# Queries held in PSUM and a new instruction order in the second attention of a two-layer block

## Chip, cores and metric

The kernel runs on one core of a Trainium2 chip. The metric is the device time of one execution in microseconds (us), lower is better. Engines: TensorE (PE in the profile, its weight loads PEld), VectorE (DVE), ScalarE (ACT), GpSimd (POOL), and SyncE (SP), which here only issues transfers. Each runs its own queue in order and waits on semaphores.

## The reference

Two layers of attention and feed-forward over x of 2 x 1024 tokens by 512, in fp32. The part around the change is the second layer's attention:

```python
qkv = jax.nn.silu(hidden_states @ qkv_w.T)          # 32 heads of 128, q, k and v
def step(kv, blk):                                  # over blocks of tokens
    cq, ck, cv = blk
    scores = jnp.einsum('bhnd,bhmd->bhnm', cq, ck) * diag_decay
    intra = jnp.einsum('bhnm,bhmd->bhnd', scores, cv)
    inter = jnp.einsum('bhnd,bhde->bhne', cq * q_decay, kv)
    kv_next = kv * block_decay + jnp.einsum('bhnd,bhne->bhde', ck * k_decay, cv)
    return (kv_next, intra + inter)
...
normed = norm_w * xf * rsqrt(mean(xf * xf) + EPS)   # over all heads
gate = jax.nn.sigmoid(hidden_states @ gate_w.T)
return gate * normed @ out_w.T
```

Its feed-forward (relu squared, a latent expert product weighted by a top-2 sum, a layer norm) is computed in the stage before it in the kernel, as both read the same normalised x.

## The kernel before

Each matrix product is made of 16-bit parts: an operand becomes `hi` (f16) and `lo` (the bf16 rest), and three matmuls stand for one (`passes`). So each tensor that TensorE reads passes ScalarE (hi) and VectorE or GpSimd (lo = value - hi).

The stage `phase_attn1` runs 64 iterations, i = 2 x head + batch b, and a last one that only drains. Iteration i projects head and batch i, attends for a = i - 1 and multiplies the gated result of o = i - 2 with the output weights. One iteration holds:
- two units of projection: UA (queries and keys) and UB (gate and values). A unit of 1024 tokens is a 2 x 2 block product made with seven half-size products instead of eight, with sums of blocks (Strassen's scheme in Winograd's form). They are A11, A12, S1 to S4 and A22, 6 matmuls of 512 columns each. A11 starts a bank "X"; ScalarE copies it out (FIRST); S2 is added onto X and copied (MIDDLE); S3 is added and copied (LAST); A22 is added, which is one quarter of the result (second keys, second values). A12 in bank "Y" plus FIRST is C11; S1 in bank "Z" plus LAST is C22; S4 onto Z plus MIDDLE is C12: VectorE's `sum_up`.
- scores and state updates and attention for a (128-column matmuls), masks, running states, squares for the later norm, and gating.
- eight output tiles for o, each added into y in SBUF by `add_out`.

PSUM has eight banks: 0, 1, 2 for X, Y, Z of both units, 3 scores, 4 updates, 5 and 7 attention, 6 and 7 output tiles. The order in each engine's queue is written out by hand in its `iteration` (GpSimd and SyncE: `even` and `odd`). GpSimd makes the lo parts of keys, decayed keys, values and weights, the sums of weight blocks (`HeadWeights.sums`) for the next unit, and adds ScalarE's squares (one buffer `sq`) into `ssum`. SyncE loads weights and decay rows and turns keys and values by transposing transfers (`turn_keys`, `turn_values`). One weight stage `w_stage` serves UA and UB in turn: load, `sums`, `act_hi` (ScalarE), `lo_part` (GpSimd).

The queries are summed, passed through Silu, split (`queries_hi`, `queries_lo`), multiplied by the decay row in place (`scaled_queries`) and split again, all in the SBUF tensor `q_f`. In `phase_norm1_ffn1` the last token block's norm is left over (`act_tail`, `dve_tail_factors`, `dve_tail_rows`) and runs at the head of `phase_attn1`, before iteration 0.

## Time and profile before

| | us |
|---|---|
| median of 3 runs | 2615.2 (2613.68 to 2618.0) |
| the profiled execution, its own time | 2614.34 |
| its span, first to last instruction | 2612.5 |
| mean granted TensorE clock | 0.985 of full |
| second attention, from 599.5 on | 2013 |

The profile gives each engine's busy time, the chain of work followed back from the last instruction, groups of instructions by line of the kernel, timelines and windows. Times inside it are from the span's start. In its names `bank` is PSUM, `region` the SBUF area with `q_f`, `k_f` and `v_f`, `x_sb` holds states and gated values, `y_sum` is y. `L1840` is the matmul of a projection product, `L1832` all others. `<-` in brackets names what ended an idle stretch.

### The profile page before, as it was taken

To read this page: it belongs to the slowest core of one execution; us is meant where nothing else is said; L and a number is where in the kernel's file an instruction comes from. 1 tells how busy PE (TensorE), PEld (TensorE's weight loads), DVE (VectorE), ACT (ScalarE), POOL (GpSimd) and SP (SyncE) were. 2 spreads that over 40 slices of the span, in tenths; PEclk is the share of its full clock that TensorE was granted. 3 is DMA by queue.
4 is the path that set the end of the run, shared out by engine and by line. 5 is a ranking of instruction groups with operands and counts; after the bars stand their busy time and mean duration, and the time that the engine had idled before them with its cause. 6 is when DMAs were issued, how large, how long until landed. Compare 5 with 4: busy or idle time off the path is not lost.

```text
span 2612.5 us, 50034 instructions
## 1 busy us (share of the span) xinstructions
PE 2412.5 (92%) x15564; PEld 1260.0 (48%) x15564; DVE 1913.5 (73%) x3023; ACT 1469.3 (56%) x2479; POOL 1641.6 (63%) x1312
## 2 busy tenths in 40 slices
PE   7999989997999999999999999999999999999996
PEld 3444444443554455554545554555445455555553
DVE  8666744445777778777777787787777778777777
ACT  6334422124666666666666666666666666666663
POOL 3344425556767666677666676777667677667664
PEclk9999999999999999999999999999999999999998
DMA  8000100101222222222222222222222222222233
GB/s 253 13 25 22 28 21 1 40 16 54 61 58 63 59 57 63 56 55 59 59 60 59 55 55 55 63 60 61 60 63 55 63 56 55 59 59 61 58 80 113
DMA packets 347492, 151.17 MB, mean 58 GB/s; under 512 B 296096, under 2 KB 317600, under 8 KB 346944
## 3 DMA queue, kind: packets, MB, share of 16 engines
q1 hardware_dynamic: 345344, 146.52, 22.8%
q10 hardware_dynamic: 2112, 4.19, 0.5%
q8 instruction: 19, 0.31, 0.0%
q14 instruction: 17, 0.14, 0.0%
HBM read 75.13 MB, written 8.40 MB: 32 GB/s over the span
## 4 chain that ended last, share of the span: by engine, by line
PE 26%; DVE 24%; issue 14%; POOL 7%; ACT 4%; DVEq 1%; POOLq 0%; ACTq 0%
PE bank L1840 17%; PE bank L1832 8%; DVE x_sb L1703 5%; DVE region L1666 4%; DVE y_sum L1726 4%; DVE region L1662 3%; DVE x_sb L1690 2%; DVE x_sb L1709 2%; DVE region L1673 2%; ACT region L1517 2%; POOL x_sb L1416 2%; POOL v_lo L1410 1%; POOL w_stage L828 1%; ACT region L1486 1%; DVE bank L1685 1%
## 5 line engine op out<-in xcount | busy, mean ns | idle before, releaser
L1840 PE MATMUL bank<-xnT_hi,w_hi 128*128 128x512 f16 x1024 | 390.3, 381 | 46.4 <-ACT region L1486 38.7
L1726 DVE TENSOR_TENSOR y_sum<-bank,y_sum 128x512 f32<-128x512 f32 x512 | 336.6, 683 | 88.6 <-PE bank L1832 88.5
L1840 PE MATMUL bank<-xnT_lo,w_hi 128*128 128x512 bf16 x1024 | 389.4, 380 | 0.0
L1840 PE MATMUL bank<-xnT_hi,w_lo 128*128 128x512 f16 x1024 | 389.4, 380 | 0.0
L1393 POOL TENSOR_TENSOR region<-region 128x512 bf16<-128x512 f32 x128 | 176.5, 1379 | 327.2 <-ACT region L1512 327.2
L1840 PE MATMUL bank<-xsum_hi,w_hi 128*128 128x512 f16 x768 | 295.1, 384 | 81.8 <-ACT region L1486 81.8
L1832 PE MATMUL bank<-ow_hi,x_sb 128*128 128x512 f16 x1024 | 351.6, 384 | 4.1 <-DVE x_sb L1720 3.5
L838 POOL TENSOR_TENSOR w_lo<-w_stage,w_hi 128x1792 bf16<-128x1792 f32 x64 | 230.0, 3594 | 118.8 <-ACT w_hi L834 118.7
L1840 PE MATMUL bank<-xsum_hi,w_lo 128*128 128x512 f16 x768 | 295.1, 384 | 0.0
L1840 PE MATMUL bank<-xsum_lo,w_hi 128*128 128x512 bf16 x768 | 295.1, 384 | 0.0
L1405 POOL TENSOR_TENSOR region<-region 128x512 bf16<-128x512 f32 x128 | 193.0, 1508 | 80.1 <-ACT region L1517 80.1
L1662 DVE TENSOR_TENSOR region<-bank,region 128x512 f32<-128x512 f32 x256 | 175.5, 685 | 51.6 <-PE bank L1840 46.0
L1400 POOL TENSOR_TENSOR region<-region,k_decay 128x512 f32<-128x512 f32 x128 | 204.8, 1600 | 11.3 <-POOL region L1393 10.7
L1486 ACT ACTIVATE region<-bank 128x512 f32<-128x512 f32 x256 | 151.3, 591 | 98.2 <-PE bank L1840 97.0
L1715 DVE SCALAR_TENSOR_TENSOR bank<-gate,bank 128x512 f32<-128x512 f32 x128 | 89.1, 696 | 150.0 <-ACT region L1550 150.0
L1666 DVE TENSOR_TENSOR region<-region 128x512 bf16<-128x512 f32 x128 | 197.3, 1541 | 0.0
L1832 PE MATMUL bank<-ow_lo,x_sb 128*128 128x512 bf16 x512 | 196.1, 383 | 0.0
L1410 POOL TENSOR_TENSOR v_lo<-region,v_hi 128x512 bf16<-128x512 f32 x128 | 152.0, 1187 | 55.7 <-ACT v_hi L1536 55.7
L1840 PEld LDWEIGHTS bank<-xnT_hi,w_hi 128*128 128x128 f16 x1024 | 100.2, 98 | 176.4 <-ACT region L1486 70.7
L1490 ACT ACTIVATE region<-region 128x512 f32<-128x512 f32 x128 | 80.2, 626 | 164.8 <-DVE region L1662 164.8
L1416 POOL TENSOR_TENSOR x_sb<-x_sb,region 128x512 f32<-128x512 f32 x128 | 162.1, 1266 | 15.9 <-ACT region L1550 15.9
L1545 ACT ACTIVATE x_sb<-x_sb 128x512 f16<-128x512 f32 (+1 forms) x128 | 73.2, 572 | 171.7 <-DVE x_sb L1703 171.7
(258 smaller groups left out, 5858.2 us busy)
## 6 DMA issues: line engine op xcount, KB each, us to landing
w_stage<-proj_w_dram SPq DMA_DIRECT2D x128, 256.0 KB, 2.8
ow_stage<-out_w_dram SPq DMA_DIRECT2D x32, 256.5 KB, 2.7
w_stage<-w_dram SPq DMA_DIRECT2D x24, 224.0 KB, 2.6
x_spill<-x_sb SPq DMA_DIRECT2D x4, 1024.0 KB, 3.9
x_sb<-x_dram SPq DMA_DIRECT2D x3, 1024.0 KB, 11.2
region<-gate_q_dram SPq DMA_DIRECT2D x5, 512.0 KB, 10.2
region<-up_q_dram SPq DMA_DIRECT2D x5, 512.0 KB, 9.3
region<-down_q_dram SPq DMA_DIRECT2D x5, 512.0 KB, 4.4
```

Source lines behind the costliest of these rows:

```text
L838: self.nc.gpsimd.tensor_tensor(self.lo[:, u], self.stage[:], self.hi[:, u], ALU.subtract).then_inc(self.done[u], 1)
L1393: nc.gpsimd.tensor_tensor(k_lo[:, b, half(n)], k_f[:, half(n)], k_hi[:, b, half(n)], ALU.subtract).then_inc(k_lo_done, 1)
L1400: nc.gpsimd.tensor_tensor(chunks4(k_f[:, half(n)]), chunks4(k_f[:, half(n)]), k_decay[:].unsqueeze(1).broadcast_to([P, CPH, CH]), ALU.mult ...
L1405: nc.gpsimd.tensor_tensor(kd_lo[:, half(n)], k_f[:, half(n)], kd_hi[:, half(n)], ALU.subtract).then_inc(kd_lo_done, 1)
L1410: nc.gpsimd.tensor_tensor(v_lo[:, half(n)], v_f[:, half(n)], v_hi[:, half(n)], ALU.subtract).then_inc(v_lo_done, 1)
L1416: nc.gpsimd.tensor_tensor(ssum[:, cols], ssum[:, cols], sq, ALU.add).then_inc(ss_done, 1)
L1486: nc.scalar.activation(dst, bank[X_BANK[u]][:], ACT.Copy).then_inc(copy_done, 1)
L1662: nc.vector.tensor_tensor(dst, src, dst, ALU.add).then_inc(add_done, 1)
L1666: nc.vector.tensor_tensor(q_lo[:, b, half(n)], q_f[:, half(n)], q_hi[:, b, half(n)], ALU.subtract).then_inc(q_lo_done, 1)
L1726: nc.vector.tensor_tensor(yt, bank[C_BANK[n % 2]][:], yt, ALU.add).then_inc(y_done, 1)
L1832: mm = nc.tensor.matmul(out, w, a, start=start and n == 0, stop=stop and n == len(pairs) - 1)
L1840: mm = nc.tensor.matmul(out[:], w, a, start=n == 0 and not onto, stop=n == len(pairs) - 1, skip_group_check=onto)
```

## The change

- The queries stay in PSUM: `sum_up` for C11 and C12 of UA writes the sum into its own bank (Y or Z), and Silu, both splits and the decay product read and write that bank. `q_f` only holds the two copies.
- Banks alternate with the batch: X is one bank for both units of an iteration (0, then 1), Y and Z take the others, so that a bank with queries is next written by A12 or S1 of UB.
- The order of all five queues changes. TensorE puts scores, updates and single output tiles between the products; ScalarE's Tanh of the gates and its last values_hi move to the next iteration; `decayed_keys_lo` and the turn of the second key half too; both `hw.sums` come first in GpSimd's half; output tile 7 is added before tile 6.
- In the feed-forward stage `hw.sums` of UA runs after block 0 instead of 1, and ScalarE instead of GpSimd makes its hi part. In `phase_attn1` ScalarE makes UB's hi part first; the last block's norm is spread over iteration 0.

The diff, cut; of the orders (`even`, `odd`, `iteration`) the new lines with their context are shown, as the old ones stand above.

```diff
             block_of_tokens(0)
+            hw.sums(pool, UA, 0, pool_turns)
             block_of_tokens(1)
-            hw.sums(pool, UA, 0, pool_turns)
-            pool.wait_ge(hw.summed, 4)
-            nc.gpsimd.tensor_copy(hw.hi[:, UA], hw.stage[:]).then_inc(hw.hi_done[UA], 1)
             hw.lo_part(pool, UA, 0, pool_turns)
...
+    X_BANK, Y_BANK, Z_BANK = ((0, 0), (1, 1)), ((2, 1), (2, 0)), ((1, 2), (0, 2))
...
+    ISSUED = (A11, A12, S2, S3, S1, A22, S4), (A11, S2, S1, S3, A22, A12, S4)
...
             def even(i, h, after=True, more=True):
                 if after:
-                    for n in range(2):
-                        turn_values(i - 1, 1, n)
+                    turn_values(i - 1, 1, 1)
+                    turn_keys(i - 1, 1)
                 if more:
                     hold(sp, hw.done[UB], h + 1, sp_turns)
                     hw.load_unit(sp, UA, h + 1)
-                for n in range(2):
-                    turn_keys(i, n)
+                turn_keys(i, 0)
                 if after:
                     hold(sp, pm_done, 2 * i, sp_turns)
                     hold(sp, st_done, NST * i, sp_turns)
                     load_decay(h)
+                turn_values(i, 0, 0)
             def odd(i, h, more=True):
-                for n in range(2):
-                    turn_values(i - 1, 0, n)
+                turn_values(i - 1, 0, 1)
+                turn_keys(i - 1, 1)
                 if more:
                     hold(sp, hw.done[UA], h + 2, sp_turns)
                     hw.load_unit(sp, UB, h + 1)
-                for n in range(2):
-                    turn_keys(i, n)
-                if more:
                     hold(sp, qd_done, 2 * (i + 1), sp_turns)
                     hold(sp, kd_done, 2 * (i + 1), sp_turns)
                     load_row_decays(h + 1)
+                turn_keys(i, 0)
+                if more:
                     hold(sp, hw.done[OW], h + 1, sp_turns)
                     hw.load_out(sp, h + 1)
+                turn_values(i, 1, 0)
...
+            def even(i, h, after=True):
+                if after:
+                    hw.sums(pool, UB, h, pool_turns)
                     values_lo(i - 1, 1)
+                    decayed_keys_lo(i - 1, 1)
                 hw.lo_part(pool, UB, h, pool_turns)
                 keys_lo(i, 0, 0)
                 decayed_keys(i, 0, h)
+                if after:
+                    squares(i - 2, 0, 1)
                 keys_lo(i, 0, 1)
+                decayed_keys(i, 1, h)
+                decayed_keys_lo(i, 0)
+                if after:
+                    squares(i - 1, 1, 0)
+                values_lo(i, 0)
+            def odd(i, h, before=True, more=True):
                 if more:
                     hw.sums(pool, UA, h + 1, pool_turns)
                 values_lo(i - 1, 1)
+                decayed_keys_lo(i - 1, 1)
+                hw.scale_out(pool, h, pool_turns)
+                keys_lo(i, 1, 0)
+                decayed_keys(i, 0, h)
                 if before:
                     squares(i - 2, 1, 1)
                 if more:
                     hw.lo_part(pool, UA, h + 1, pool_turns)
+                keys_lo(i, 1, 1)
+                decayed_keys(i, 1, h)
                 decayed_keys_lo(i, 0)
                 hw.lo_out(pool, h, pool_turns)
+                squares(i - 1, 0, 0)
                 values_lo(i, 0)
...
+            def queries(i, b, n):
                 act.wait_ge(add_done, adds(i, UA, (C12, C11)[n]))
-                nc.scalar.activation(q_f[:, half(n)], q_f[:, half(n)], ACT.Silu).then_inc(act_done, 1)
+                nc.scalar.activation(q_bank(b, n), q_bank(b, n), ACT.Silu).then_inc(act_done, 1)
...
             def iteration(i, b, h, project=True, attend=True, after=True, before=True, more=True):
+                a, first = i - 1, project and not after
                 if before:
                     squares(a - 1, 1)
+                if project:
+                    copy_out(i, b, UA, FIRST, q_f[:, half(1)])
+                if first:
+                    act_tail_sqrt(act, NBLK - 1)
+                if after:
+                    values_hi(i - 1, 1)
+                if before:
+                    gated_hi(a - 1, 1)
+                if project:
+                    queries(i, b, 1)
+                    copy_out(i, b, UA, MIDDLE, q_f[:, half(0)])
+                    queries_hi(i, b, 1)
+                    if b == 0 and after:
+                        hw.act_hi(act, UB, h)
+                    wait(act, kd_lo_done, 2 * i - 1)
+                    copy_out(i, b, UA, LAST, k_f[:, half(0)])
+                if first:
+                    act_tail_rows(act, NBLK - 1)
+                if after:
+                    gates(i - 1, 1 - b, 1)
+                if attend:
+                    scores_hi(a, 0)
+                if project:
+                    scaled_queries_hi(i, b, 1)
+                    keys(i, b, 0)
+                    keys(i, b, 1)
+                    keys_hi(i, b, 0)
                 if after:
                     gates(i - 1, 1 - b, 0)
                 if project:
                     if b == 1 and more:
+                        act.wait_ge(prod_done, prod(i, UA, S4))
                         hw.act_hi(act, UA, h + 1)
+                    wait(act, g_done, 2 * i - 2)
+                    copy_out(i, b, UB, FIRST, gate[:, b, half(1)])
+                    queries(i, b, 0)
                     queries_hi(i, b, 0)
                 if attend:
+                    states_hi(a, 0)
+                if project:
+                    copy_out(i, b, UB, MIDDLE, gate[:, b, half(0)])
+                    keys_hi(i, b, 1)
+                if attend:
                     scores_hi(a, 1)
                 if project:
                     decayed_keys_hi(i, 0)
+                    scaled_queries_hi(i, b, 0)
+                    wait(act, v_lo_done, 2 * i - 1)
+                    copy_out(i, b, UB, LAST, v_f[:, half(0)])
                 if attend:
                     states_hi(a, 1)
+                if project and b == 1:
+                    wait(act, c_done, NOUT * (i - 1))
+                    hw.act_hi_out(act, h)
                 if attend:
                     squares(a, 0)
                 if project:
+                    values(i, b, 0)
+                    decayed_keys_hi(i, 1)
+                    values(i, b, 1)
                 if attend:
                     gated_hi(a, 0)
+                if project:
+                    values_hi(i, 0)
...
-            act_tail(act, NBLK - 1)
+            hw.act_hi(act, UB, 0)
             iteration(0, 0, 0, attend=False, after=False, before=False)
...
+                src = bank[(Y_BANK if n == C11 else Z_BANK)[b][u]][:]
+                dst = src if u == UA and n != C22 else joined
+                nc.vector.tensor_tensor(dst, src, joined, ALU.add).then_inc(add_done, 1)
+            def q_bank(b, n):
+                return bank[(Y_BANK if n else Z_BANK)[b][UA]][:]
             def queries_lo(i, b, n):
-                dve.wait_ge(qk_hi_done, fours(i, (Q0, Q1)[n]))
-                nc.vector.tensor_tensor(q_lo[:, b, half(n)], q_f[:, half(n)], q_hi[:, b, half(n)],
+                dve.wait_ge(qk_hi_done, q_of(i, n))
+                nc.vector.tensor_tensor(q_lo[:, b, half(n)], q_bank(b, n), q_hi[:, b, half(n)],
                                         ALU.subtract).then_inc(q_lo_done, 1)
...
                 if before:
                     gated_lo(a - 1, 0)
                     gated(a - 1, b, 1)
+                if project:
+                    sum_up(i, b, UA, C11, q_f[:, half(1)])
+                if before:
                     gated_lo(a - 1, 1)
                     add_out(o, b, 0)
                 if attend:
                     mask_scores(a, 0, attend_head)
+                if before:
+                    add_out(o, b, 1)
+                if project:
+                    queries_lo(i, b, 1)
+                    scaled_queries(i, b, 1, h)
+                    sum_up(i, b, UA, C22, k_f[:, half(0)])
+                if attend:
+                    states(a, 0)
                 if before:
                     add_out(o, b, 2)
+                    add_out(o, b, 3)
                 if attend:
                     scores_lo(a, 0)
+                if project:
+                    scaled_queries_lo(i, b, 1)
+                    sum_up(i, b, UA, C12, q_f[:, half(0)])
+                if first:
+                    dve_tail_rows(dve, NBLK - 1, range(2))
                 if before:
                     add_out(o, b, 4)
                     add_out(o, b, 5)
                 if attend:
+                    mask_scores(a, 1, attend_head)
                 if project:
                     queries_lo(i, b, 0)
                 if attend:
+                    states_lo(a, 0)
+                if project:
+                    scaled_queries(i, b, 0, h)
+                if attend:
                     states(a, 1)
+                    scores_lo(a, 1)
+                if project:
+                    scaled_queries_lo(i, b, 0)
+                if first:
+                    dve_tail_rows(dve, NBLK - 1, range(2, TPB))
+                if project:
+                    sum_up(i, b, UB, C22, v_f[:, half(0)])
                 if attend:
                     states_lo(a, 1)
+                if before:
+                    add_out(o, b, 7)
+                if attend:
+                    gated(a, ab, 0)
+                if project:
+                    sum_up(i, b, UB, C11, gate[:, b, half(1)])
+                    sum_up(i, b, UB, C12, gate[:, b, half(0)])
                 if before:
                     add_out(o, b, 6)
...
-            dve_tail_rows(dve, NBLK - 1)
             iteration(0, 0, 0, attend=False, before=False)
...
                 if b == 0:
                     pe.wait_ge(hw.done[u], h + 1)
-                if u == UA:
                     wait(pe, add_done, adds(i - 1, UB, C11))
                 else:
                     pe.wait_ge(act_done, acts(i, K1))
+                product(bank[X_BANK[b][u]], u, b, A11).then_inc(prod_done, 1)
...
+            def product_2(i, b, u):
+                if u == UA:
+                    wait(pe, add_done, adds(i - 1, UB, C12))
+                else:
+                    pe.wait_ge(qd_lo_done, 2 * i + 2)
+                product(bank[Y_BANK[b][u]], u, b, A12).then_inc(prod_done, 1)
+            def product_5(i, b, u):
+                if u == UB:
+                    pe.wait_ge(qd_lo_done, 2 * i + 1)
+                elif not (isinstance(i, int) and i == 0):
+                    pe.wait_ge(act_done, acts(i - 1, V1))
+                product(bank[Z_BANK[b][u]], u, b, S1).then_inc(prod_done, 1)
...
-                    wait(pe, y_done, Y0 + NOUT * a)
+                    wait(pe, y_done, Y0 + NOUT * a - 1)
...
-                pe.wait_ge(y_done, Y0 + NOUT * o + n - 1)
+                pe.wait_ge(y_done, Y0 + NOUT * o + max(n - 1, 0))
...
             def iteration(i, b, h, project=True, attend=True, out=True):
                 a, o, ab, before = i - 1, i - 2, 1 - b, h - 1
                 if project:
                     product_1(i, b, UA, h)
+                    product_2(i, b, UA)
+                if out:
+                    output(o, 0, before)
+                if project:
                     product_6(i, b, UA)
                 if attend:
                     scores(a, ab, 0)
                 if out:
+                    output(o, 1, before)
+                if project:
+                    product_7(i, b, UA)
+                if out:
+                    output(o, 2, before)
+                if project:
+                    product_5(i, b, UA)
+                if attend:
+                    update(a, ab, 0)
                 if project:
                     product_4(i, b, UA)
+                if out:
+                    output(o, 3, before)
+                if project:
                     product_3(i, b, UA)
+                if out:
+                    output(o, 4, before)
+                if project:
                     product_1(i, b, UB, h)
                 if attend:
                     scores(a, ab, 1)
+                if out:
+                    output(o, 5, before)
+                if attend:
+                    update(a, ab, 1)
+                if project:
+                    product_6(i, b, UB)
                     product_5(i, b, UB)
                 if out:
+                    output(o, 6, before)
+                if project:
                     product_7(i, b, UB)
                 if out:
+                    output(o, 7, before)
                 if attend:
                     attention(a, ab, 0)
                 if project:
+                    product_4(i, b, UB)
+                    product_2(i, b, UB)
                     product_3(i, b, UB)
                 if attend:
                     attention(a, ab, 1)
```

## Rows read from the trace of the kernel before

**Rows 1.** The page, part 1: busy us (share of the span) xinstructions.
```profile
PE 2412.5 (92%) x15564; PEld 1260.0 (48%) x15564; DVE 1913.5 (73%) x3023; ACT 1469.3 (56%) x2479; POOL 1641.6 (63%) x1312
```

**Rows 2.** Windows by stage: length, busy us of each engine, PEclk, DMA.
```profile
599.50:661.40 61.90, 47.96 (x262) 23.23 (x262) 35.83 (x58) 37.20 (x62) 44.03 (x31) 0.92 0.24 65
...
661.40:2564.60 1903.20, 1789.52 (x12274) 961.79 (x12273) 1486.87 (x2294) 1209.61 (x2076) 1316.34 (x986) 0.99 0.25 59
...
2564.60:2612.50 47.90, 24.52 (x170) 14.33 (x170) 32.56 (x61) 13.12 (x22) 14.77 (x13) 0.73 0.42 141
```

**Rows 3.** Timeline of PE: start, us, form, [idle before <-releaser].
```profile
660.75 0.38 PE L1840 MATMUL bank<-xnT_hi,w_hi 128*128 128x512 f16 x1
...
1437.71 0.83 PE L1832 MATMUL bank<-region 128*128 128x128 f16 x12
...
1454.17 0.39 PE L1840 MATMUL bank<-xnT_hi,w_hi 128*128 128x512 f16 x1 [0.83 <-ACT region L1486]
...
1459.61 0.39 PE L1840 MATMUL bank<-xnT_hi,w_hi 128*128 128x512 f16 x1 [0.17 <-DVE gate L1662]
...
1464.93 0.39 PE L1840 MATMUL bank<-xsum_hi,w_hi 128*128 128x512 f16 x1 [2.56 <-ACT region L1486]
...
2563.15 0.33 PE L1832 MATMUL bank<-region,x_sb 128*128 128x128 f16 x3
```

**Rows 4.** The chain that ended last: A12 and S3 of UA in three heads.
```profile
1283.01 2.59 PE bank L1840 x12
...
1345.54 2.59 PE bank L1840 x12
...
1406.61 2.59 PE bank L1840 x12
```

**Rows 5.** Timeline of GpSimd and ScalarE ahead of the longest gap.
```profile
1461.97 1.27 POOL L1416 TENSOR_TENSOR x_sb<-x_sb,region 128x512 f32<-128x512 f32 x1
...
1463.27 0.60 ACT L1550 ACTIVATE region<-bank 128x512 f32<-128x512 f32 x1 [3.68 <-POOL x_sb L1416]
...
1464.28 0.59 ACT L1486 ACTIVATE region<-bank 128x512 f32<-128x512 f32 x1
```

**Rows 6.** Windows: a stretch behind the longest gap, in a fourth head.
```profile
1341.00:1343.00 2.00, 1.70 (x5) 0.59 (x6) 0.76 (x2) 0.73 (x2) 0.94 (x1) 0.50 0.63 128
```

**Rows 7.** Groups by form, one head from 1345.6: busy us, mean ns, idle before.
```profile
L1666 DVE TENSOR_TENSOR region<-region 128x512 bf16<-128x512 f32 x4 | 6.3, 1569 | 0.0
...
L1685 DVE TENSOR_TENSOR bank<-bank,decay 128x512 f32<-128x512 f32 x4 | 2.8, 692 | 2.6 <-PE bank L1832 2.6
...
L1405 POOL TENSOR_TENSOR region<-region 128x512 bf16<-128x512 f32 x4 | 6.1, 1516 | 2.3 <-ACT region L1517 2.3
...
L834 ACT ACTIVATE w_hi<-w_stage 128x1792 f16<-128x1792 f32 x3 | 5.1, 1691 | 0.1
...
L838 POOL TENSOR_TENSOR w_lo<-w_stage,w_hi 128x1792 bf16<-128x1792 f32 x2 | 7.2, 3596 | 4.5 <-ACT w_hi L834 4.5
...
L825 POOL TENSOR_TENSOR w_stage<-w_stage 128x256 f32<-128x256 f32 x2 | 1.5, 728 | 0.0
```

**Rows 8.** DMA issues: bytes if any, median us from issue to landing.
```profile
kT_lo<-region SPq DMA_TRANSPOSE x128, 2.5
```

**Rows 9.** Timeline, iterations 0 and 1: norm rows on ScalarE, zeroes on GpSimd.
```profile
602.88 2.93 ACT L973 ACTIVATE y_sum<-y_sum,y_small 128x512 f32<-128x512 f32 x4 [1.23 <-DVE y_small L168]
...
630.58 6.96 POOL L1462 MEMSET y_sum<- 128x4096 f32 x2
```

**Rows 10.** Timeline where feed-forward block 1 follows block 0.
```profile
412.22 1.15 POOL L897 TENSOR_TENSOR xnT_lo<-y_sum,xnT_hi 128x512 bf16<-128x512 f32 x1
...
415.51 0.21 ACT L970 ACTIVATE y_small<-y_small 128x4 f32<-128x4 f32 x1 [11.87 <-DVE y_small L149]
...
426.34 0.69 DVE L1102 TENSOR_SCALAR y_sum<-bank 128x512 f32<-128x512 f32 x1 [0.28 <-PE bank L1142]
...
426.87 0.62 POOL L1025 TENSOR_SCALAR h_hi<-y_sum 128x512 f16<-128x512 f32 x1 [13.49 <-ACT y_sum L1058]
```

More of the change, by code:

```diff
@@ L982, in dve_tail_factors, with dve_tail_rows @@
         norm_factors(nc, dve, ystep, c + 2 * TPB, small, mv, TPB, ysd, j + 1)
-    def dve_tail_rows(dve, j):
-        for i in range(TPB):
+    def dve_tail_rows(dve, j, tiles=range(TPB)):
+        for i in tiles:
             n = TPB * j + i + 1
@@ L1458, in _ @@
             nc.gpsimd.memset(ssum[:], 0.0).then_inc(pool_set, 1)
-            even(0, 0, attend=False)
+            even(0, 0, after=False)
             pool.wait_ge(x1_done, NT)
@@ L1730, in iteration @@
                 a, o, ab = i - 1, i - 2, 1 - b
+                first = project and not attend
                 attend_head = h if b else (h - 1 if h is not None else HEADS - 1)
@@ L1995, in _ @@
             sum_squares(0)
-            outputs(NIT - 1, range(4), HEADS - 1)
+            for n in range(4):
+                output(NIT - 1, n, HEADS - 1)
             sum_squares(1)
-            outputs(NIT - 1, range(4, NOUT), HEADS - 1)
+            for n in range(4, NOUT):
+                output(NIT - 1, n, HEADS - 1)
 def decay_tables():
```

226 lines of the change are left out of this document (66 added, 160 removed).

## The prediction

> **What bounds the kernel now.** I read the busy shares first: TensorE is busy 92% of the span and VectorE 73% [rows 1]. The stages come next: the second attention takes 2013 of the 2612.5 us; its 62 full iterations (a head is two) run from TensorE's first product at 660.75 to its last attention group at 2563.3, 1902.6 us, with VectorE at 24.0, ScalarE at 19.5 and GpSimd at 21.2 us per iteration [rows 2, 3]. The chain that ended last gives the period: 61.07 us per head, and every fourth head 62.53 [rows 4]. The idle time in front of TensorE's instructions says where it goes: four gaps in a head, 0.17 twice, 0.83 and 2.56 [rows 3]. A matmul's end is modelled 0.38 us after its start while the next starts 0.216 after it, so each gap costs its bracket and 0.16 more: 0.33 + 0.99 + 0.33 + 2.72 = 4.37 us. TensorE's own queue is thus 61.07 - 4.37 = 56.7 us a head, 28.3 an iteration. It checks with its parts: 108 matmuls of 512 columns at 0.216 (12 take 2.59 [rows 4]) and 90 of 128 columns at 0.0555 ((0.83 - 0.22)/11 [rows 3]) are 28.3.
>
> The longest gap is no lack of an engine but an order: GpSimd's squares end at 1463.23, ScalarE's squares start at 1463.27, and only behind them comes the copy of 1464.28 for which TensorE's next product waits until 1464.93 [rows 3, 5]. GpSimd's squares stand last in its half of the order, behind weights, sums and values. The gap of 0.83 is the same thing in small: the copy of UB's S3 stands behind states and decayed keys on ScalarE. The fourth-head surcharge, 62.53 - 61.07 = 1.46 us, is the clock: after that idle stretch the granted clock stood at 0.50, the 1.2 GHz level [rows 6].
>
> **Queries in PSUM.** No instruction is added or dropped; four kinds change operands. In SBUF, VectorE's queries_lo takes 1569 ns beside GpSimd, though 128x512 work with a PSUM operand takes 692 [rows 7]. Two of them per iteration: 2 x (1.57 - 0.69) = 1.8 us, so VectorE falls from 24.0 to 22.2 at most. None of this is on TensorE's path by itself; it buys slack. The bounds are 0 and 1.8 us of VectorE's time per iteration, and I take the second, as the mask over scores already reads and writes a bank in place at that price.
>
> A rule of the Trainium skill speaks against this part: VectorE: DVE Perf Modes, "Rules for kernel authors", advises copying PSUM to SBUF first when many operations follow. By the cycle table of the same page (120 against 58 fixed cycles) six operations would be 0.4 us dearer per iteration, an estimate from that page; the trace has the mask at 692 ns and shows no such surcharge beside the additions of the shape. Even with it VectorE would stay at 22.6.
>
> **The new order, walked through.** Let t = 0 be the start of A11 of unit UA; a product takes 1.29, an output tile 0.65, scores 0.67, updates 0.67 and 0.50, attention 1.17 and 1.33. Without stalls the products of UA start at 0 (A11), 1.29 (A12), 3.23 (S2), 5.84 (S3), 7.78 (S1), 9.74 (A22), 11.68 (S4), those of UB at 13.62 (A11), 16.73 (S2), 18.02 (S1), 19.96 (S3), 23.07 (A22), 24.36 (A12), 25.65 (S4); the end is 28.3. A reader of a finished group starts about 0.20 after TensorE's next start, a copy takes 0.60 [rows 5] and TensorE resumes 0.05 after it: 0.85 in all. Then:
> - S2, S3 and A22 of UA wait for copies ready at 2.14, 5.37 and 7.98: slack 1.1, 0.47, 1.8. Those of UB at 15.8, 18.9, 22.1: slack 1.0, 1.1, 1.0. The new order has other work of TensorE between every such pair, and ScalarE's queue has each copy in front of what waits for VectorE.
> - S4 of UA waits for VectorE's C22 (after S1, so 9.27 + 0.69 = 9.95): slack 1.7. A11 of UB waits for ScalarE's second keys, 11.85: slack 1.8.
> - Banks: query bank 2 must be free at 18.0 and VectorE is done with it at 13.8; query bank 0 or 1 at 24.4, done at 22.5 (VectorE works back to back from 16.4, its queue 21.2 long by my count); the last sums end at 26.5 and 27.8, needed at 28.3 and 29.6.
> - Updates: the second half of the keys is turned an iteration later, behind the values in SyncE's queue. GpSimd ends it at 5.8, then SyncE has four transposes, 2.5 each from issue to landing [rows 8]: one after the other they would land at 15.8, and the update is at 16.2; issued ahead of each other's landing they have some 4 of slack.
> - GpSimd: at row prices the odd iteration runs sums of weights 2.9 (four of 0.73), the weights' low part 3.6 from 16.6 (ScalarE's high part, 1.7, waits for S4 and ends at 14.9), keys, outputs, squares until 27.1 [rows 7]. The next ScalarE squares want them at 28.5, so the wait that cost 2.72 is gone with 1.4 to spare; with every key instruction at its contended price (GpSimd's 1.5 to 1.7) still 0.4.
>
> So each of the 62 iterations should take 28.3: 62 x 28.3 = 1754.6 against 1902.6, **-148.0 us**. That includes the clock surcharges, as no long gap is left. Lower price of what remains: 0. Upper, if the nearest old pair gap stays (0.33 to 0.99): 1 us per iteration, +62.
>
> **Before it, iterations 0 and 1.** They run 599.6 to 660.75 now, 61.2 us for 41.2 of work [rows 2, 3]. UB's high part moves ahead of iteration 0, and the last block's norm goes between ScalarE's and VectorE's pieces. Walked as above with nothing on TensorE but the 18.1 us of products, iteration 0 gets small stalls (1.5, as the copy for S3 stands behind the first Silu, whose sum waits for the norm's factors; 1.3 behind four norm rows of 0.73 on ScalarE [rows 9]; 0.9 twice where nothing lies between product and copy; 0.7 behind VectorE's norm rows) and ends at 623.0. In iteration 1 GpSimd fills y for 6.96 us [rows 9], now ahead of weight sums (2.9), values_lo and decayed_keys_lo(0, 1) (1.2 each): from 625.2 to 637.5. ScalarE's second keys wait for that, and they were wanted at 633. That costs 4.6, the late transposes 2.6 more, and it ends at 653.6: **-7**. Bounds: 0, and -20 if TensorE never stopped (41.2 us of work); the stalls named make more than -12 unlikely.
>
> **In the feed-forward.** ScalarE now makes UA's high part after block 0 and waits for GpSimd's sums: 413.4 + 2.9 = 416.3, and 1.7 more to 418.0, where the square root started at 415.51. VectorE reaches block 1's ReLU as much later, and there it waits only 0.28 for TensorE, so TensorE has no cover: **+2.6** [rows 10]. Bounds 0 to 4. GpSimd's dropped cast was hidden; its 2.9 us earlier sums are covered by its 13.5 us of waiting before block 1's first h_hi, which stays within it.
>
> **Drain.** From 2563.3, 49.2 us. The last update needs keys turned late, some 9 to 12 us after 2563.3, and stands behind six output tiles and two groups of scores that VectorE paces; the second attention group waits for seven sums, not eight. I put 0 (-2 to +2).
>
> **Sum.** 2612.5 - 148.0 - 7 + 2.6 = 2460.1 us of span. The profiled run was timed 2614.3, 1.8 above its span, and the median of the runs shown is 2615.2, 0.9 above that: 2460.1 + 1.8 + 0.9 = 2463 us.
>
> **Rivals.**
> - *Small stalls stay* (20%). For: S3's slack is 0.47, and my walk lets every engine start at its earliest. Against: a late step has to eat the slack first. 0.2 to 0.8 us per iteration: 2475 to 2512.
> - *The gap moves* (12%). One stall per head of the old size comes back at another wait, most likely in ScalarE's queue, where over thirty instructions wait in order for three engines; the old order has such a stall in the trace: 2 us or more per head, 2525 to 2600.
> - *Slower* (6%): GpSimd's squares come late. ScalarE's squares now head its iteration, ahead of the copy for S2. If GpSimd's odd iteration, whose low part of the weights waits for ScalarE, which waits for S4, ran over 28.5 us, TensorE would idle every head. It decides once that idling exceeds the 4.8 us a head that the change frees (148.0/31), so GpSimd would need 5 to 6 us more than its 27.1; its whole queue of 21.2 per iteration with stretches of free time speaks against it. 2625 to 2680.
> - *No change* (1%): VectorE being the bound. At 22.2 of 28.3 it is not.
> - *Gapless* (61%): 2452 to 2475.
>
> **Chances and range.** The measurement tells 0.2%, 5 us, from no change. Faster: 61 + 20 + 12 = 93%; within it 1%; slower 6%. The range goes from 2450 (-12 at the start, 0 in the feed-forward, -2 in the drain, 2451) to 2515, the end of the small-stall case; 0.81 lies within.
>
> **What would show it.** Right: a period near 56.7 per head, TensorE's gaps in a full head under 0.5 us in sum, no window at 1.2 GHz between iterations 2 and 63, queries_lo at 0.69, ScalarE's squares no longer released by GpSimd. Wrong: a gap in front of S3 of UA or a UB product named for a ScalarE copy (small stalls); ScalarE's squares waiting for GpSimd (slower); key transposes landing after 16 us of the iteration; a stretch at 1.2 GHz under full load.

## The result and the profile after

The kernel after takes 2466.4 us (median of 4 runs, 2463.4 to 2468.1), the kernel before 2614.7 beside it: a ratio of 0.9429 (0.9417 to 0.9440). The prediction said 2463 and a range of 2450 to 2515. The number is close, but two of its terms were off by 6 us each and in opposite directions, so the sum is the least informative part of it. The profiled execution has a span of 2461.2 us, which divides like this:

| stretch of TensorE | before | after | measured | predicted |
|---|---|---|---|---|
| start to the first product of iteration 0 | 599.6 | 596.0 | -3.6 | +2.6 |
| iterations 0 and 1 | 61.2 | 60.7 | -0.5 | -7 |
| the 62 full iterations | 1902.6 | 1756.8 | -145.8 | -148.0 |
| drain | 49.2 | 47.7 | -1.5 | 0 |
| span | 2612.5 | 2461.2 | -151.3 | -152.4 |

The page's first part, after; it answers to [rows 1] (some records of matmuls are missing, 15265 of 15564, so TensorE's busy time is a little low):

```profile
PE 2357.1 (96%) x15265; PEld 1262.0 (51%) x15564; DVE 1783.3 (72%) x3023; ACT 1446.7 (59%) x2480; POOL 1521.0 (62%) x1311
```

The windows of the last three stretches (length; busy PE, PEld, DVE, ACT, POOL; granted clock, DMA), against [rows 2]:

```profile
595.97:656.69 60.72, 45.88 (x254) 21.74 (x259) 38.65 (x58) 34.90 (x60) 39.17 (x28) 0.94 0.25 63
656.69:2413.46 1756.77, 1743.71 (x12031) 966.73 (x12276) 1355.63 (x2294) 1186.80 (x2076) 1201.12 (x987) 1.00 0.27 64
2413.46:2461.20 47.74, 20.63 (x171) 12.48 (x170) 33.18 (x63) 14.09 (x24) 15.86 (x13) 0.85 0.44 148
```

VectorE fell from 24.0 to 1355.6/62 = 21.9 us per iteration (forecast 22.2), and the clock is 1.00 through all 62. The chain that ended last, three heads of it, against [rows 4]:

```profile
1308.56 2.59 PE bank L1881 x12
...
1365.23 2.59 PE bank L1881 x12
...
1421.90 2.59 PE bank L1881 x12
```

The period is 56.67 in every head, with no fourth-head surcharge; (2385.29 - 685.19)/30 is 56.67 too. In the timeline of TensorE from 656.69 to 2413.46 no idle time stands in brackets. The gaps of [rows 3] are gone; those that are left lie in iterations 0 and 1 and in the feed-forward:

```profile
428.19 0.39 PE L1144 MATMUL bank<-xnT_hi,region 128*128 x1 [2.28 <-DVE y_sum L1104]
...
488.31 0.39 PE L1144 MATMUL bank<-xnT_hi,region 128*128 x1 [1.50 <-DVE y_sum L1104]
...
595.97 0.38 PE L1881 MATMUL bank<-xnT_hi,w_hi 128*128 128x512 f16 x1 [1.78 <-PEq L1002]
...
603.92 0.61 PE L1881 MATMUL bank<-xsum_hi,w_hi 128*128 128x512 f16 x1 [3.90 <-ACT region L1500]
...
623.57 0.39 PE L1881 MATMUL bank<-xnT_hi,w_hi 128*128 128x512 f16 x1 [1.83 <-DVE region L1693]
...
639.67 0.39 PE L1881 MATMUL bank<-xnT_hi,w_hi 128*128 128x512 f16 x1 [2.74 <-ACT region L1525]
...
644.21 0.28 PE L1873 MATMUL bank<-x_sb,kT_hi 128*128 128x128 f16 x2 [2.41 <-DMA kT_lo<-region]
```

The groups by form of one head from 1400, against [rows 7]:

```profile
L1414 POOL TENSOR_TENSOR region<-region,k_decay 128x512 f32<-128x512 f32 x4 | 5.1, 1277 | 0.7 <-POOL region L1407 0.5 <-ACT region L1515 0.2
...
L1419 POOL TENSOR_TENSOR region<-region 128x512 bf16<-128x512 f32 x4 | 4.6, 1160 | 0.0
...
L1700 DVE TENSOR_TENSOR region<-bank,region 128x512 bf16<-128x512 f32 x4 | 2.7, 680 | 0.0
```

queries_lo (L1700) went from 1569 to 680 ns, and GpSimd's operations fell with it: decayed_keys_lo from 1516 to 1160.

### The profile page after: what moved, and what is told of

It reads as the page before. It is cut to its first block, busy times and chain, and to the rows that moved or that the text cites. A ratio compares the mean times of both kernels' runs of the same rounds, so it can differ in the third digit from the quotient of the medians.

```text
span 2461.2 us, 49712 instructions
## 1 busy us (share of the span) xinstructions
PE 2357.1 (96%) x15265; PEld 1262.0 (51%) x15564; DVE 1783.3 (72%) x3023; ACT 1446.7 (59%) x2480; POOL 1521.0 (62%) x1311
## 4 chain that ended last, share of the span: by engine, by line
PE 72%; DVE 2%; issue 1%; ACT 1%; POOL 0%; SPq 0%; DMA 0%; DVEq 0%
PE bank L1881 46%; PE bank L1873 26%; POOL y_sum L1476 0%; DVE y_sum L1760 0%; DVE y_sum L991 0%; DVE y_sum L1866 0%; DVE y_small L160 0%; ACT y_sum L975 0%; DMA kT_lo<-region 0%; SPq L1338 0%; POOL v_lo L1424 0%; DVE x_sb L1737 0%; ACT w_hi L834 0%; PE bank L2034 0%; ACT region L1500 0%
## 5 line engine op out<-in xcount | busy, mean ns | idle before, releaser
L1407 POOL TENSOR_TENSOR region<-region 128x512 bf16<-128x512 f32 x128 | 161.9, 1265 | 370.8 <-ACT region L1529 370.8
L1881 PE MATMUL bank<-xnT_lo,w_hi 128*128 128x512 bf16 x898 | 340.3, 379 | 0.0
L1881 PE MATMUL bank<-xsum_lo,w_hi 128*128 128x512 bf16 x673 | 256.4, 381 | 0.0
L1500 ACT ACTIVATE region<-bank 128x512 f32<-128x512 f32 x256 | 152.7, 597 | 153.4 <-PE bank L1881 151.3
L1414 POOL TENSOR_TENSOR region<-region,k_decay 128x512 f32<-128x512 f32 x128 | 163.4, 1276 | 22.3 <-POOL region L1407 16.1
L1567 ACT ACTIVATE region<-bank 128x512 f32<-128x512 f32 x128 | 76.4, 597 | 151.5 <-PE bank L1873 147.7
L1881 PEld LDWEIGHTS bank<-xnT_hi,w_lo 128*128 128x128 bf16 x1024 | 100.2, 98 | 120.8
L1873 PE MATMUL bank<-x_sb 128*128 128x128 f16 (+1 forms) x1536 | 158.8, 219 | 1.7 <-DVE y_sum L1760 1.5
L1873 PEld LDWEIGHTS bank<-ow_hi,x_sb 128*128 128x128 f16 (+1 forms) x1024 | 100.3, 98 | 111.2 <-DVE y_sum L1760 4.1
L1500 ACT ACTIVATE gate<-bank 128x512 f32<-128x512 f32 x128 | 76.4, 597 | 135.5 <-PE bank L1881 131.4
L1693 DVE TENSOR_TENSOR region<-bank,region 128x512 f32<-128x512 f32 x128 | 88.1, 689 | 93.0 <-PE bank L1881 78.2
```

Of the source, the lines that this page charges most:

```text
L1407: nc.gpsimd.tensor_tensor(k_lo[:, b, half(n)], k_f[:, half(n)], k_hi[:, b, half(n)], ALU.subtract).then_inc(k_lo_done, 1)
L1414: nc.gpsimd.tensor_tensor(chunks4(k_f[:, half(n)]), chunks4(k_f[:, half(n)]), k_decay[:].unsqueeze(1).broadcast_to([P, CPH, CH]), ALU.mult ...
L1500: nc.scalar.activation(dst, bank[X_BANK[b][u]][:], ACT.Copy).then_inc(copy_done, 1)
L1567: nc.scalar.activation(sq, bank[O_BANK[n]][:], ACT.Square).then_inc(sq_done, 1)
L1693: nc.vector.tensor_tensor(dst, src, joined, ALU.add).then_inc(add_done, 1)
L1873: mm = nc.tensor.matmul(out, w, a, start=start and n == 0, stop=stop and n == len(pairs) - 1)
```

## The experiments

The runs were made in three groups, on three chips. The kernel before, run beside each group, took 2615.9, 2615.6 and 2615.8 us, and the kernel after, run again beside the last group, 2466.2. Differences from the kernel after use its medians (2466.4 and 2466.2). The time to the first mark of the feed-forward varied by 3.8 us between profiled runs (389.4 to 393.2), so small edits are also read from mark to mark inside the traces.

### How much of the gain is one order

```
                 hw.scale_out(pool, h, pool_turns)
+                squares(i - 1, 0, 0)
                 if more:
                     hw.sums(pool, UB, h + 1, pool_turns)
                 hw.lo_out(pool, h, pool_turns)
                 values_lo(i, 0)
-                squares(i - 1, 0, 0)
```

> The kernel before, with GpSimd's squares of the first half put ahead of the sums of UB in the odd iteration; nothing else moved. If the long gap was an order and not a lack of an engine, the gap of 2.56 (2.72 lost) per head goes or shrinks to one of the pair's small ones (0.17 to 0.83), and with it the fourth-head surcharge of 1.46, as no idle stretch is left that ends at 1.2 GHz: 31 x 2.72 = 84 and 11 of surcharge, about 2520 us; with a remaining gap of 0.83, 2550. Rival: the stall only moves, because VectorE or GpSimd is too loaded in the old order: then 2590 to 2615, and the page names another releaser for a gap of 2 us.

Measured: 2531.0 us against 2615.9, ratio 0.9676 (0.9660 to 0.9693). TensorE's remaining gaps in one head:

```profile
1420.62 0.39 PE L1840 MATMUL bank<-xnT_hi,w_hi 128*128 128x512 f16 x1 [0.82 <-ACT region L1486]
1426.07 0.39 PE L1840 MATMUL bank<-xnT_hi,w_hi 128*128 128x512 f16 x1 [0.17 <-DVE gate L1662]
1430.37 0.39 PE L1832 MATMUL bank<-ow_hi,x_sb 128*128 128x512 f16 x1 [0.25 <-POOL ow_lo L852]
```

One instruction moved gives 84.9 us. The gap of 2.56 and the clock's surcharge are gone; these three and one of 0.16 remain, 0.82 + 0.17 + 0.25 + 0.16 and 0.16 more for each, 2.04 us, and 56.67 + 2.04 = 58.71 is the period (58.77 from one gap of 0.82 to the next head's). So the long gap was an order, as the prediction read it.

### The new order without the operands in PSUM

```
+                if u == UA and n != LAST:
+                    wait(act, qd_lo_done, 2 * i)            # copy_out
-                dst = src if u == UA and n != C22 else joined
-                nc.vector.tensor_tensor(dst, src, joined, ALU.add)
+                nc.vector.tensor_tensor(joined, src, joined, ALU.add)
             def q_bank(b, n):
-                return bank[(Y_BANK if n else Z_BANK)[b][UA]][:]
+                return q_f[:, half(n)]
```

> The kernel after, with the queries back in SBUF (the joined product, Silu, high and low parts and decay on the old buffer) and the new order kept. If the order alone carries the gain and the operands only buy slack: VectorE goes from 21.7 to about 23.5 us per iteration of 28.3, GpSimd's squares, done 1.87 before ScalarE wants them, slip by less than that, the period stays 56.7 and the time within 5 us of 2466. Rival, the operands are needed: two more locked operations of 1.5 us per iteration push VectorE's low parts or GpSimd's squares past their slack, a gap of 0.5 to 2 us per head comes back, 2485 to 2530.

Measured: 2529.0 us, ratio 0.9667 (0.9651 to 0.9683): 63 us dearer than the kernel after. The first theory, mine, falls. A merged timeline of this kernel, all engines, in one odd iteration:

```profile
1471.94 3.59 POOL L838 TENSOR_TENSOR w_lo<-w_stage,w_hi 128x1792 bf16<-128x1792 f32 x1
...
1473.02 3.06 DVE L1701 TENSOR_TENSOR region<-region 128x512 bf16<-128x512 f32 x1
...
1476.01 1.64 DVE L1744 TENSOR_TENSOR x_sb<-x_sb 128x512 bf16<-128x512 f32 x1
...
1477.57 1.76 DVE L1708 TENSOR_TENSOR region<-region,q_decay 128x512 f32<-128x512 f32 x1
...
1479.36 0.63 ACT L1517 ACTIVATE region<-region 128x512 f16<-128x512 f32 x1 [3.63 <-DVE region L1708]
...
1479.90 0.58 ACT L1502 ACTIVATE region<-bank 128x512 f32<-128x512 f32 x1
...
1480.53 0.39 PE L1882 MATMUL bank<-xnT_hi,w_hi 128*128 128x512 f16 x1 [1.34 <-ACT region L1502]
```

It is one chain. queries_lo (L1701 here) reads two SBUF operands and starts while GpSimd runs its 3.59 us; it ends 0.55 after GpSimd's end, the decay (L1708) comes late, ScalarE's high part waits 3.63 us for it, and the copy behind it in ScalarE's queue is what TensorE wants. With a further gap of 0.38 and 0.16 for each it is 2.04 us a head. The two waits that this edit adds ahead of ScalarE's copies end none of its idle times in these heads. The chain has (2454.10 - 690.20)/30 = 58.80, 31 x 2.13 = 66. The kernel after has GpSimd's operation in the same place and doesn't feel it in the query; here `states_lo` (L1743), which has both inputs in SBUF, is the one held, 2.23 us, and no gap of TensorE follows:

```profile
1438.08 3.60 POOL L838 TENSOR_TENSOR w_lo<-w_stage,w_hi 128x1792 bf16<-128x1792 f32 x1
...
1439.39 0.68 DVE L1700 TENSOR_TENSOR region<-bank,region 128x512 bf16<-128x512 f32 x1
...
1439.99 2.23 DVE L1743 TENSOR_TENSOR x_sb<-x_sb 128x512 bf16<-128x512 f32 x1
```

The mean, 1.57 against 0.68 us, understates what the operands do: what counts is the one instance in an odd iteration that takes 3.06. The Trainium skill has the rule (SBUF — State Buffer, "Who interferes with whom"): a VectorE instruction with two SBUF inputs contends with a GpSimd instruction that reads SBUF, through a pair of ports that is an exclusive lock. The rows agree: 0.68 with a bank as operand, 3.06 without. Below, "lock" stands for this. Queries in banks under the old order were not tried, as that order needs the banks for products.

### Slack of GpSimd's squares and of ScalarE's queue

GpSimd's odd iteration ended as before, the rival "slower" of the prediction:

```
-                hw.lo_out(pool, h, pool_turns)
-                squares(i - 1, 0, 0)
-                values_lo(i, 0)
+                if more:
+                    hw.sums(pool, UB, h + 1, pool_turns)     # out of the even iteration
+                hw.lo_out(pool, h, pool_turns)
+                values_lo(i, 0)
+                squares(i - 1, 0, 0)
```

> The kernel after, with GpSimd's odd iteration ended as in the kernel before: sums of UB, low part of the output weights, low part of the values, squares. The squares then end 2.9 (sums) + 1.2 (values) later, at about 30.8 of an iteration of 28.3, and ScalarE's squares head its iteration, ahead of the copy for S2: slack of the squares 1.87 and of S2 1.1, so the stall is 4.1 - 1.87 - 1.1 = about 1.1 to 2.3 us per head, 35 to 70 us: 2500 to 2540, with ScalarE's squares released by GpSimd. Rival, the operations simply fit into GpSimd's idle time elsewhere: within 5 us of 2466.

Measured: 2480.4 us, ratio 0.9481 (0.9465 to 0.9497), 14 us dearer than after. The timeline of ScalarE and the gap on TensorE:

```profile
1405.42 0.60 ACT L1568 ACTIVATE region<-bank 128x512 f32<-128x512 f32 x1 [4.01 <-POOL x_sb L1430]
...
1406.56 0.39 PE L1882 MATMUL bank<-xsum_hi,w_hi 128*128 128x512 f16 x1 [0.27 <-ACT region L1501]
```

The mechanism and the releaser are as expected, the squares end 4.1 later (30.7 after the iteration's start, 26.6 in the kernel after), but the stall is 0.43 a head instead of 1.1: I had left out that ScalarE idles 0.62 between its squares and the copy. 31 x 0.44 = 13.6.

An idle copy of 128x896 on ScalarE, behind gated_hi and ahead of Silu and the copy for S3, once and three times per iteration:

```
+                if before and project:
+                    for n in range(K):                       # K = 1, K = 3
+                        act.wait_ge(extra_done, at + K * (i - 2) + n)
+                        nc.scalar.activation(extra[:], xnT_hi[:, 0, SEQ:SEQ + 896], ACT.Copy).then_inc(extra_done, 1)
```

> The kernel after, with one ScalarE copy of 128x896 per iteration (of data that nothing uses) behind the second gated high part, ahead of Silu of the queries and of the copy for S3 of UA: about 0.95 us more. In the trace of the kernel after ScalarE idles 0.43 before that Silu and 0.62 before that copy, and the copy is done 0.5 before S3. If those are its true slacks (1.55 in sum), nothing moves: period 56.7, time within 5 us of 2466. Rival, the new order has no room and the slack of 0.47 named for S3 is the whole room: stall of 0.5 us per iteration, 2490 to 2510.

> The kernel after, with three such ScalarE copies of 128x896 per iteration instead of one, one behind the other: about 2.9 us. With one, 0.31 of idle time was left ahead of the copy for S3 and 0.5 between its end and S3; the other two take 1.9 more, so S3 is late by 1.9 - 0.8 = 1.1 and the gap costs 0.16 more: 62 x 1.2 = 77 us, 2543, and more if the clock falls behind the gaps. Rival: the order around it takes it up (queues of the other engines shift along, TensorE finds other work): under 30 us, 2466 to 2495.

Measured: 2465.9 with one (ratio 0.9428, 0.9412 to 0.9443), no change; 2536.7 with three (0.9694, 0.9679 to 0.9710), 70 us dearer where 77 were expected. The rows with three:

```profile
1398.48 2.91 ACT L1590 ACTIVATE extra<-xnT_hi 128x896 f16<-128x896 f16 x3
...
1402.45 0.39 PE L1886 MATMUL bank<-xsum_hi,w_hi 128*128 128x512 f16 x1 [0.94 <-ACT region L1501]
...
1431.90 0.39 PE L1886 MATMUL bank<-xsum_hi,w_hi 128*128 128x512 f16 x1 [0.94 <-ACT region L1501]
```

29.45 per iteration instead of 28.33, 62 x 1.12 = 69 us. So ScalarE has some 1.5 us of room ahead of S3 (0.43 + 0.62 idle, 0.5 between the copy's end and S3, read from the kernel after; with three copies 2.9 more of work cost 1.1), and beyond it each 0.1 us costs 6 us. The prediction's slack of 0.47 for S3 holds.

### Why the feed-forward got faster

```
             block_of_tokens(0)
-            hw.sums(pool, UA, 0, pool_turns)
             block_of_tokens(1)
+            hw.sums(pool, UA, 0, pool_turns)
+            pool.wait_ge(hw.summed, 4)
+            nc.gpsimd.tensor_copy(hw.hi[:, UA], hw.stage[:]).then_inc(hw.hi_done[UA], 1)
             hw.lo_part(pool, UA, 0, pool_turns)
...
-            hw.act_hi(act, UA, 0)                            # ScalarE, ahead of the square root
```

> The kernel after, with its part in the feed-forward undone: GpSimd makes UA's sums behind block 1 and casts the high part itself, ScalarE has nothing of the weights there. By the prediction's account this part costs 2.6 us, so undoing it gains 2.4 to 2.6: 2464 us. Rival, read from the traces of before and after: TensorE's gap ahead of block 2 was 4.83 before (VectorE's last norm step took 3.43 instead of 0.16 while GpSimd made the weights' low part of 3.59, and TensorE then ran at 1.2 GHz for a while) and is 1.50 after, so undoing it loses 3.3 + 2.4 - 2.4: 2469.7 us, with the 4.83 us gap back and VectorE's small steps long exactly under GpSimd's low part.

Measured: 2470.5 us, ratio 0.9447 (0.9434 to 0.9460), 4.1 dearer. From TensorE's gap of 1.33 inside block 0 (389.80 in before, 389.40 in after) to the start of iteration 0 it is 209.9 us, 209.8 in the kernel before and 206.6 in the kernel after. The norm's steps on VectorE, GpSimd, the gap of TensorE ahead of block 2 and the window behind it:

```profile
476.71 1.53 DVE L164 TENSOR_SCALAR y_small<-y_small 128x4 f32<-128x4 f32 x1
...
478.48 3.43 DVE L168 SCALAR_TENSOR_TENSOR y_small<-y_small,y_mv 128x4 f32<-128x4 f32 x1
...
478.30 3.59 POOL L838 TENSOR_TENSOR w_lo<-w_stage,w_hi 128x1792 bf16<-128x1792 f32 x1
...
491.12 0.61 PE L1145 MATMUL bank<-xnT_hi,region 128*128 x1 [4.80 <-DVE y_sum L1105]
...
491.00:495.00 4.00, 3.88 (x10) 1.37 (x11) 1.75 (x3) 1.23 (x2) 1.21 (x2) 0.50 0.24 98
```

A step over four numbers per lane, 0.16 us elsewhere, takes 3.43 as it ends with GpSimd's 3.59; TensorE then waits 4.80 us and resumes at 1.2 GHz. Without the cast and with the sums earlier, GpSimd's low part catches only one step in the kernel after:

```profile
474.07 3.58 POOL L838 TENSOR_TENSOR w_lo<-w_stage,w_hi 128x1792 bf16<-128x1792 f32 x1
...
475.92 1.75 DVE L149 TENSOR_SCALAR y_small<-y_mv 128x4 f32<-128x4 f32 x1
```

The gap is 1.50 there and the clock stays up behind it. (In six of the eight profiles of kernels with this feed-forward the clock falls somewhat ahead of that place instead and no gap shows; block 2 takes 60.1 to 60.2 us in all eight.) Sums and cast stand right ahead of the low part and moved together (4.7 us of GpSimd's time, 473.57 to 478.30 here); no run parts the two. The predicted cost is there too, 2.28 + 0.16 ahead of block 1. It goes if ScalarE makes the high part behind the norm rows of block 0:

```
             block_of_tokens(0)
+            act_tail_sqrt(act, 0)
+            act_tail_rows(act, 0)
             hw.act_hi(act, UA, 0)
-            with act.Fori(1, NBLK) as j:
+            block_of_tokens(1)
+            with act.Fori(2, NBLK) as j:
```

> The kernel after, with ScalarE's high part of UA moved behind the square root and the norm rows of block 0 instead of ahead of them. The gap of 2.28 ahead of block 1 is then gone, as ScalarE idles some 5 us behind the rows: -2.4 us, 2464. Rival: the norm rows behind it are as critical, and the gap ahead of block 1 stays because VectorE's rows, not the square root, release the ReLU: within 0.5 us of 2466.

Measured: 2462.3 us, ratio 0.9416 (0.9403 to 0.9429), and no gap at block 1; 4 less than after where 2.4 were expected. From the gap of 1.33 to iteration 0 it is 3.6 less. 2.2 of it is this gap; the other 1.4 is a stretch at a lower clock (0.73 from 540 to 545) that the profiled run of after has in block 3 and this one has not. It is no accident of one profile. All eight profiles of kernels with the stall at block 1 lose another 1.4 to 1.7 us to a lower clock outside block 2: six right behind the stall (0.80 and 0.77 from 428 to 432 and 432 to 436 in `after_again`), two in block 3. The three with this edit lose none. So the stall goes with a loss of some 4 us and not 2.4. But the kernel before has a slow stretch in block 3 too (0.70 from 544 to 548), without that stall: why the clock falls there stays open.

### Iterations 0 and 1

```
+                if not after:                                # iteration 0 only
+                    pool.wait_ge(rms_step, RMS_STEP0)
                 hw.lo_part(pool, UB, h, pool_turns)
```

> The kernel after, with one wait added: GpSimd's low part of UB's weights in iteration 0 waits until VectorE's norm factors of the last block are done. If VectorE's step of 2.85 us (0.16 elsewhere) is long because GpSimd's 3.58 us operation shares its port, it falls to 0.16, the norm factors are done 2.7 earlier, the first sum, Silu and the copy for S3 with them, TensorE's gap of 3.90 falls to about 1, and the products at 1.2 GHz behind it (8 x 0.21 = 1.7) go back to 2.4 GHz: -4.4 us, 2462. Rival: the step is long for a reason of its own (it was long in the trace before any such operation, or it waits for an answer of ScalarE), then nothing changes but GpSimd's later low part: 2466 to 2468.

Measured: 2463.2 us, ratio 0.9422 (0.9409 to 0.9435). The rows of after, and then of this kernel:

```profile
597.73 3.58 POOL L838 TENSOR_TENSOR w_lo<-w_stage,w_hi 128x1792 bf16<-128x1792 f32 x1
...
598.48 2.85 DVE L160 TENSOR_TENSOR y_small<-y_small 128x4 f32<-128x4 f32 x1
```

```profile
598.62 0.16 DVE L160 TENSOR_TENSOR y_small<-y_small 128x4 f32<-128x4 f32 x1
...
599.66 3.59 POOL L838 TENSOR_TENSOR w_lo<-w_stage,w_hi 128x1792 bf16<-128x1792 f32 x1 [1.74 <-DVE y_small L168]
...
601.37 0.39 PE L1883 MATMUL bank<-xsum_hi,w_hi 128*128 128x512 f16 x1 [1.21 <-ACT region L1502]
```

The step falls from 2.85 to 0.16, the gap from 3.90 to 1.21, and the slow clock behind it (0.61 from 604 to 608 in after) is gone. From the first product to the gap for kT_lo it is 44.3 us instead of 48.2: -3.9 of the 4.4 expected, 3.0 in the medians.

```
-            for b in range(2):
-                nc.gpsimd.memset(y[:, b * NTB:(b + 1) * NTB, :], 0.0).then_inc(y_done, 1)
...
+                if isinstance(o, int) and o < 2:             # add_out of the first head
+                    nc.vector.tensor_copy(yt, bank[C_BANK[n % 2]][:]).then_inc(y_done, 1)
```

> The kernel after, without GpSimd's filling of y with zeros: the first head's sixteen output tiles are copied to y instead of added. If the fill of 6.96 us is what makes the second half of the keys late in iteration 1 (GpSimd's sums, low parts, then SyncE's transposes behind it), the gaps of 2.74 and 2.41 go, 5.15 + 0.3 = 5.5 us: 2461. Rival: the norm rows on VectorE (which wait for ScalarE's rows and contend with GpSimd's keys) hold the second keys as well, then the gaps shrink by 1 or 2 us only: 2464 to 2466.

Measured: 2461.2 us, ratio 0.9411 (0.9398 to 0.9423), 5.0 less. (The loop over heads starts one head later for it.) The gap of 2.74 is gone and that of 2.41 is 0.84. From the first product of iteration 0 to the start of iteration 3 it is 83.4 us instead of 89.2, -5.8: 4.3 by the gaps, and 1.6 because the clock no longer stands at 0.59 from 644 to 648 (4 x 0.41).

Then all three edits together, and with VectorE's last norm rows behind the sum C22 of UB:

> The kernel after with the three edits of the last runs together: GpSimd's low part of iteration 0 waits for the norm factors, y isn't filled, ScalarE's high part of UA stands behind the norm rows of block 0. If their gains are of three places on TensorE's path they add up: by the stretches between the same marks of their traces, 4.0 + 4.9 + 2.4 to 3.6, so about 11 to 12 us less than the kernel after beside it: 2454 to 2456. Rival: the starts of the two stalls in iterations 0 and 1 hide one another (an earlier start of iteration 0 only lengthens the wait for x or the transposes): 2458 to 2461.

> The kernel with all three edits, and in iteration 0 VectorE's last two pairs of norm rows moved behind the sum C22 of UB. TensorE waited 1.83 us for that sum (S4 of UB) behind rows that take 1.7 each beside GpSimd. If the sum is all that waits, 1.7 to 2.0 less than with the three edits alone. Rival: the rows release the last block's spill, for which iteration 1 waits on ScalarE and VectorE, and what is gained ahead of S4 is lost in iteration 1: within 0.7 us of it.

Measured: 2451.4 us, ratio 0.9371 (0.9357 to 0.9384), for the three, 14.9 less than the kernel after beside it and the best of all; 2453.9, 0.9381 (0.9368 to 0.9394), with the rows moved. From the first product to iteration 3 the three have 672.67 - 593.56 = 79.1 us, -10.1 where the single edits had -3.9 and -5.8, and with the 3.6 of the feed-forward that is 13.7 us, against 13.3 for the single edits: they add up, and the rival that they hide one another falls. The medians say 14.9 for the three and 12.0 for the sum of the single ones, more than the 11 to 12 expected; these 3 us are not accounted for. Moving the rows only moved the stall, as its rival said; ScalarE's copy now waits for the transfer of the last block's rows (the spill), which starts 23.8 us after the first product instead of 22.9:

```profile
617.30 0.39 PE L1888 MATMUL bank<-xnT_hi,w_hi 128*128 128x512 f16 x1 [1.46 <-DVE gate L1696]
...
621.58 0.60 ACT L1503 ACTIVATE region<-bank 128x512 f32<-128x512 f32 x1 [6.84 <-DMA x_spill<-x_sb]
...
622.23 0.39 PE L1888 MATMUL bank<-xsum_hi,w_hi 128*128 128x512 f16 x1 [2.17 <-ACT region L1503]
```

1.46 for 1.83, but 2.17 for 0.86 behind it, and 0.9 us more from the first product to the gap for kT_lo. The medians differ by 2.5, more than the 0.7 that the rival allowed.

## Why the prediction was right, and where it was not

- **The 62 iterations** (-148.0, measured -145.8). The reading held in each of its signs: period 56.67, no gap, clock 1.00, ScalarE's squares no longer released by GpSimd. The 2.2 us are rounding: 28.3 for 28.335, times 62.
- **GpSimd's squares** were to end at 27.1 and ended at 26.6, with 1.87 to spare where I had 1.4. Delaying them by 4.1 made the kernel 14 us slower than after, far from the 148 that the rival needed.
- **Queries in PSUM.** "None of this is on TensorE's path by itself; it buys slack" missed in size: in the new order the slack it buys is worth 63 us, because the long GpSimd operation now lies beside the queries. The new order with its queries in SBUF (2529.0) is no faster than the old order with one line moved (2531.0): the last 63 us need order and operands together. I priced the lock by a mean (1.57) and never by its longest instance. The forecast of the whole was not hurt, as the walk had the bank operand in it.
- **The feed-forward** (+2.6, measured -3.6). The stall at block 1 came (2.44). The step that failed puts GpSimd's share at nothing ("GpSimd's dropped cast was hidden", the sums "covered"). Together they moved the low part off a small step of the norm that had been held for 3.43 us, worth 3.3 us and 2.4 more of slow clock at block 2 (24.6 us there before, 22.2 after).
- **Iterations 0 and 1** (-7, measured -0.5). The same lock, at the stall that I put at 1.5 us before S3 of UA: it was 3.90, since UB's high part, moved ahead, puts its low part on top of the norm factors, and 1.6 of slow clock came behind it (4 x 0.39). The stall for the second keys, 4.6 forecast, was 2.74; the late transposes, 2.6 forecast, 2.41, with 1.6 of slow clock that I had not counted. The sum behind the norm rows cost 1.83, not 0.7, and 0.16 comes on top of each of the nine gaps.
- **Drain** (0, measured -1.5), within its bounds; no experiment was made on it. Both kernels have the lock there too, in the second batch's norm steps (five steps of 0.89 to 1.19 us each, 0.17 elsewhere).

The two misses of about 6 us cancel. The first is the lock and the clock behind it (5.7 us by marks); of the second they are 3.9 of 6.5, the rest being the clock behind the late keys and several small stalls. That the total is 1 us from the span is luck.

## What to carry to other kernels

Ask of every long GpSimd instruction which VectorE instructions can fall beside it, small ones too; those with two SBUF operands, or a small step on a critical chain, can then cost nearly its whole length, so give them a bank as operand (shown here for 128x512) or make GpSimd wait. Price contention by the longest instance, not the mean, and look at the queue behind its reader. In a hand-written order, first look for the instruction whose late place holds a later one of another engine: here one moved line was 85 of 150 us.

## What the runs showed of the hardware

- VectorE's steps of 128x4 elements took 2.85 and 3.43 us beside a GpSimd operation of 3.58 and 3.59, and 0.16 without one; also steps with one SBUF input and constants (L164, 1.53 beside a cast of 1.69; L149, 1.75 beside the low part). An operation of 128x512 with one operand in a bank took 0.68 in the middle of a GpSimd operation of 3.60.
- TensorE stood at the 1.2 GHz level for the next 4 us behind an idle time of 4.80, for part of them behind 3.90 and behind 2.74 and 2.41 close together, and not behind 1.21, nor behind 0.94 in every iteration. That added 1.6 to 2.4 us in each place. Behind 2.28 it fell in six profiles and not in two others. It also fell in block 3 of the feed-forward with no gap just ahead.
- The operations on the queries that read or write a bank took 0.59 to 0.60 us on ScalarE and 0.68 to 0.70 on VectorE; the same with the queries in SBUF and no GpSimd operation beside them took 0.62 to 0.63 and 0.68 to 0.69.
